# The first pair of token tiles opens with another product, and its splits, its turns and the next tokens' loads are reordered

**Profile.** How to read it: one execution, slowest core, us unless ns; L and a number is a source line. 1 busy time by engine, 2 the same in 40 slices (tenths; PEclk the granted TensorE clock), 3 DMA queues, 4 the chain that set the end, 5 groups by cost and what they waited for, 6 DMA issues and landing times.

```text
span 365.9 us, 5466 instructions
## 1 busy us (share of the span) xinstructions
PE 345.0 (94%) x1822; PEld 301.1 (82%) x1822; DVE 233.1 (64%) x497; ACT 106.7 (29%) x194; POOL 49.3 (13%) x43
## 2 busy tenths in 40 slices
PE   0999999999999989969899999999999999999995
PEld 0999998999879988848788888888888888888884
DVE  3769998994744877669557457366366366376313
ACT  3443353211520555032123123123123123123100
POOL 2000100000130000033041031031031032022000
PEclk9999999999999999989999999999999999999998
DMA  8999620203300000062604404504504404504003
GB/s 220 228 228 224 128 78 3 57 2 130 90 2 0 0 3 0 24 132 82 155 2 160 109 0 155 114 0 148 121 0 149 120 0 147 122 0 148 0 0 115
DMA packets 35160, 31.06 MB, mean 85 GB/s; under 512 B 12198, under 2 KB 31178, under 8 KB 35146
## 3 DMA queue, kind: packets, MB, share of 16 engines
q1 hardware_dynamic: 34410, 30.10, 32.3%
q10 hardware_dynamic: 736, 0.79, 0.7%
HBM read 21.29 MB, written 9.58 MB: 84 GB/s over the span
## 4 chain that ended last, share of the span: by engine, by line
PE 75%; DVE 15%; DMA 5%; ACT 1%; SPq 1%; issue 1%; ACTq 0%; DVEq 0%
PE ps L459 20%; PE ps L461 19%; PE ps L460 19%; PE ps L533 5%; PE ps L495 5%; DMA raw<-in_L_cond_W 4%; DVE turned L897 3%; PE ps L500 2%; DVE slots L919 2%; DVE w0m L914 1%; PE ps L528 1%; DVE w1g L901 1%; SPq L274 1%; DVE w0m L919 1%; DMA x_odd<-in_x 1%; DVE w1h L901 1%
## 5 line engine op out<-in xcount | busy, mean ns | idle before, releaser
L495 PE MATMUL ps<-ar_m,w1f 128*128 128x304 f32 x128 | 33.3, 338 | 0.0
L440 POOL TENSOR_TENSOR w1f<-x_turned_even,w1f 128x1024 fp32r<-128x1024 f32 x8 | 19.6, 2454 | 77.3 <-ACT w1f L690 77.3
L500 PE MATMUL ps<-ar_m,w1f 128*128 128x152 f32 x128 | 28.1, 240 | 1.5 <-DVE ar_m L919 1.5
L459 PE MATMUL ps<-w1g,w0m 128*128 128x512 f32 (+1 forms) x80 | 28.4, 355 | 0.4 <-DVE w1g L901 0.4
L459 PE MATMUL ps<-w1f,w0m 128*128 128x256 f32 x64 | 19.5, 305 | 9.7 <-DVE w0m L914 9.7
L431 POOL TENSOR_TENSOR ar_m<-a_raw,ones 128x128 fp32r<-128x128 f32 x8 | 3.9, 488 | 181.7 <-DMA a_raw<-in_L_cond_lora_As 181.7
L461 PE MATMUL ps<-w1g,w0m 128*128 128x512 f32 (+1 forms) x80 | 27.8, 347 | 0.0
L460 PE MATMUL ps<-w1g,w0m 128*128 128x512 f32 (+1 forms) x80 | 27.7, 347 | 0.0
L690 ACT ACTIVATE outs<-ps 128x512 f32<-128x512 f32 x24 | 14.3, 597 | 44.9 <-PE ps L461 37.1
L459 PE MATMUL ps<-w0m,w1f 128*128 128x512 f32 x64 | 25.5, 399 | 0.4 <-ACT outs L690 0.4
L500 PEld LDWEIGHTS ps<-ar_m,w1f 128*128 128x128 f32 x128 | 23.7, 191 | 2.0 <-DVE ar_m L919 1.7
(11 more groups left out here) (184 smaller groups left out, 908.8 us busy)
## 6 DMA issues: line engine op xcount, KB each, us to landing
out_y<-outs SPq DMA_DIRECT2D x32, 256.0 KB, 2.2
raw<-in_L_cond_W SPq DMA_DIRECT2D x58, 128.0 KB, 7.2
x_even<-in_x SPq DMA_DIRECT2D x32, 128.0 KB, 2.9
x_odd<-in_x SPq DMA_DIRECT2D x32, 128.0 KB, 3.2
b0w<-bw_scratch SPq DMA_DIRECT2D x32, 72.5 KB, 2.3
raw<-in_L_cond_W ACTq DMA_DIRECT2D x6, 128.0 KB, 4.7
bw_scratch<-bw_hi SPq DMA_DIRECT2D x1, 580.0 KB, 2.9
bw_scratch<-bw_lo SPq DMA_DIRECT2D x1, 580.0 KB, 3.9
```

Source lines behind the costliest of these rows:

```text
L440: nc.gpsimd.tensor_tensor(out=x_part(x_lo, t).rearrange("p k (b j) -> p b k j", b=4), in0=by_chunk(x_turned_blocks[t][:, :]), in1=x_part(x ...
L459: nc.tensor.matmul(out_, a_hi, b_hi, start=first, stop=False, skip_group_check=shared)
L495: return nc.tensor.matmul(bank[:, 0:A_LO.stop], hi[:, k, :], ar_m[:, k, :], start=(k == 0), stop=(k == KT - 1))
L500: nc.tensor.matmul(bank[:, AR_HI.start:A_HI.stop], lo[:, k, :], ar_m[:, k, AR_HI.start:A_HI.stop], start=False, stop=False)
```

**Starting point.**

| | before |
|---|---|
| median of 3 runs | 370.7 us |
| the profiled execution's own time | 367.68 us |
| its span | 365.9 us |
| PE busy | 345.0 us (94%) |
| DVE busy | 233.1 us (64%) |
| ACT busy | 106.7 us (29%) |
| POOL busy | 49.3 us (13%) |
| mean granted TensorE clock | 0.993 |

**Computes.**

```python
def _L0(x, adapter, W, b, lora_As, lora_Bs):          # 8 sequences x 256 tokens x 1024
    base = einsum('bti,oi->bto', x, W) + b
    h = einsum('bti,bir->btr', x, lora_As[adapter])   # one adapter of rank 16 per sequence
    return base + einsum('btr,bro->bto', h, lora_Bs[adapter]) * 2
def _L1(x, language, W, Wr, A, B):                    # 8 experts of rank 16
    base = einsum('btd,od->bto', x, W)
    logits = einsum('btd,ed->bte', x, Wr) + 5 * one_hot(language)[:, None, :]
    topw, topi = top_k(logits, 2)
    gates = sum(one_hot(topi) * softmax(topw)[..., None], axis=-2)
    h = einsum('btd,erd->bter', x, A)
    return base + 2 * einsum('bter,bte,eor->bto', h, gates, B)
x = x + _L0(x, ...)
x = x + _L1(x, ...)
```

**Patch.** In the first pair, TensorE begins with A11 B11 and sums x A0 and the router columns after it; h is turned after the S1 product, and its router part is added after A12 B21. VectorE and ScalarE split T3, T4 and all four S sums ahead of the gate, and VectorE turns the next pair's tokens between the gate and the second U sum. The loads of the next tokens wait for three split sums (even tile) and four (odd tile), in every pair; before, both waited for four. In the last pair the stores of C21 and C22 change places. The other pairs' products keep their order.

```diff
+            def store_last_pair(n):
+                store_n2(n, 0, 3, c12_done)
+                store_n1(n, 0, 0, c11_done)
+                store_n1(n, 1, 2, c21_done)
+                store_n2(n, 1, 1, c22_done)
             def fetch_pair(n):
                 s = slot_id(n)
-                sp.wait_ge(s_lo_done, 4 * n)
                 for t in range(2):
+                    sp.wait_ge(s_lo_done, 4 * n - 1 + t)
                     load_x(n, t)
...
-            store_pair(PAIRS - 1)
+            store_last_pair(PAIRS - 1)
...
# TensorE: sum_ar, turn_h and add_lora0_ar are the old lines of pair, as functions
+            def pair(n, first_pair=False):
+                if first_pair:
+                    pe.wait_ge(x_lo_done, 1)
+                    pe.wait_ge(b11_lo_done, HALF)
+                    pe.wait_ge(t4_made, 2)
+                else:
+                    sum_ar(n)
+                    pe.wait_ge(c11_done, n)
+                strassen(BANK_A, tokens(0, 0), m_part(0, HI, LO)).then_inc(p1_summed, 1)
+                if first_pair:
+                    sum_ar(n, first_pair)
+                else:
+                    turn_h(n)
...
                 strassen(BANK_C, token_sum(S1), m_part(0, HI2, LO2)).then_inc(p5_summed, 1)
+                if first_pair:
+                    turn_h(n, first_pair)
+                if not first_pair:
+                    add_lora0_ar(n)
...
                 strassen(BANK_A, tokens(0, 1), m_part(1, HI, LO), more=True).then_inc(x_used, 1)
+                if first_pair:
+                    pe.wait_ge(bias_done, 3)
+                    add_lora0_ar(n)
...
# ScalarE
-            for i in range(2):
+            for i in range(HALF):
                 last_columns_high(i)
+                if i:
+                    t_high(T4, i - 1)
+                if i == 3:
+                    s_high(0, S1)
                 lower_high(i)
-                for which in (T2, T3, T4):
-                    t_high(which, i)
-            last_columns_high(2)
-            lower_high(2)
-            t_high(T2, 2)
-            last_columns_high(3)
-            s_high(0, S1)
-            lower_high(3)
-            h_low_part(0)
+                t_high(T2, i)
+                t_high(T3, i)
             act.wait_ge(t4_lo_done, 2)
             p1_out(0)
-            h_out(0)
+            t_high(T4, 3)
             act.wait_ge(b22_lo_done, 2 * HALF)
             s_high(0, S4)
-            t_high(T2, 3)
+            h_low_part(0)
             s_high(0, S2)
+            act.wait_ge(t3_lo_done, HALF)
+            s_high(0, S3)
+            h_out(0)
             p5_out(0)
-            t_high(T3, 2)
-            t_high(T3, 3)
-            t_high(T4, 2)
-            t_high(T4, 3)
             exp_gap(0)
-            s_high(0, S3)
+            g_high(0)
             next_x(1, 0)
-            g_high(0)
             next_x(1, 1)
...
# VectorE
-            for i in range(2):
+            for i in range(HALF):
                 ar_low(i)
                 last_columns_of_t(i)
+                if i:
+                    t_low(T4, i - 1)
+                if i == 3:
+                    s_low(0, S1)
                 lower_low(i)
                 t_low(T2, i)
+                make_t4(i)
                 t_low(T3, i)
-                make_t4(i)
-                t_low(T4, i)
-            ar_low(2)
-            last_columns_of_t(2)
-            lower_low(2)
-            t_low(T2, 2)
-            ar_low(3)
-            s_low(0, S1)
+            s_low(0, S4)
             stack_h(0)
-            lower_low(3)
-            last_columns_of_t(3)
-            s_low(0, S4)
-            t_low(T2, 3)
+            t_low(T4, 3)
             s_low(0, S2)
-            make_t4(2)
-            make_t4(3)
+            s_low(0, S3)
             gate(0)
-            t_low(T3, 2)
-            t_low(T3, 3)
-            t_low(T4, 2)
-            t_low(T4, 3)
+            for t in range(2):
+                turn_x(1, t)
             dve.wait_ge(t4_lo_done, HALF)
             make_u2(0)
-            s_low(0, S3)
-            for t in range(2):
-                turn_x(1, t)
             g_low(0)
             make_s(1)
             make_u3(0)
```

More of the change, by code:

```diff
@@ L541, in on_n2, with sum_ar @@
                 return n2_of(row) if count == 4 else row.rearrange("p (a c) -> p a c", a=2)
-            def pair(n, first_pair=False):
+            def sum_ar(n, first_pair=False):
                 for t in range(2):
@@ L549, in pair, with turn_h @@
                     begin_ar(n, t, first_pair)
[L550 to L555, removed]
+            def turn_h(n, first_pair=False):
                 pe.wait_ge(h_stacked, n + 1)
@@ L562, in pair, with add_lora0_ar @@
                 last.then_inc(h_turned, 1)
+            def add_lora0_ar(n):
+                pe.wait_ge(hT_done, n + 1)
+                pe.wait_ge(b0w_in, 64 * (n + 1))
+                for t in range(2):
+                    last = nc.tensor.matmul(ps[:, BANK_AR + t, AR_LO], hT[:, t * P:(t + 1) * P], b0w[:, O:WIDE], start=False,
+                                            stop=True, skip_group_check=True)
+                last.then_inc(ar_summed, 1)
+            def pair(n, first_pair=False):
[11 more added lines that the diff above has]
+                    turn_h(n)
                 pe.wait_ge(s_lo_done, 4 * n + 1)
@@ L569, in pair @@
                 strassen(BANK_C, token_sum(S1), m_part(0, HI2, LO2)).then_inc(p5_summed, 1)
-                pe.wait_ge(hT_done, n + 1)
-                pe.wait_ge(b0w_in, 64 * (n + 1))
                 if first_pair:
-                    pe.wait_ge(bias_done, 3)
-                for t in range(2):
-                    last = nc.tensor.matmul(ps[:, BANK_AR + t, AR_LO], hT[:, t * P:(t + 1) * P], b0w[:, O:WIDE], start=False,
-                                            stop=True, skip_group_check=True)
-                last.then_inc(ar_summed, 1)
+                    turn_h(n, first_pair)
+                if not first_pair:
+                    add_lora0_ar(n)
                 pe.wait_ge(p1_copied, n + 1)
```

**Outcome.** Change in run time: -2.4%.

The changed kernel takes 360.65 us (median of 4 runs, 359.77 to 361.5) against 370.38 us for the kernel before (4 runs): a ratio of 0.9758, 95% interval 0.9732 to 0.9784, so about 9.7 us faster. In a second comparison, on one chip with the experiments, it took 360.84 us against 369.74: 0.9748, interval 0.9718 to 0.9778. The prediction of 363.6 us, with a range down to 362.3, lies above both.

What follows compares the result with a forecast made beforehand. TensorE was taken to bound the kernel almost everywhere, so only its waits could give time. Terms: -8.6 + 1.5 - 0.4, with 0.4 us left for small waits, gives -7.1 us: 363.6 us, range 362.3 to 366.0.

Steps and rivals of the forecast that it cites:

- VectorE's queue: TensorE's 3.3 us wait for the gated low part, put down to the odd tile's turning at 160.33 us ahead of it.
- the new opening: First pair opens with A11 B11 while VectorE splits the adapter columns; the 1.5 us wait should go whole.
- The new wait: TensorE waits for the first pair's stacked rows, estimated at 143.3 us, after S1 ends at 141.8: 1.5 us added.
- The stretch: First to second pair's S1 opening, 34.7 us against 27.65 one pair later: 7.1 us too many.
- small waits: Allowance of 0.4 us left in the sum for small waits.
- the end: Last pair: one store less behind the last sum, an estimated saving of 0.4 us.
- The forecast way to a slower kernel: S3 product held until tokens land, with late gate and longer stacked-row wait: 373 us; slower given 0.02.
- The gate: Gate starts some 3 us later than before; the two products behind it should still cover that.

**Why the prediction was right in its direction and too small in its size.**

**The main cause: the next pair's tokens load earlier.** The tokens' half of the change is this: the last S sum is split ahead of the gate, so that the next pair's tokens load and are turned earlier. In the kernel before, the loads of the second pair's tokens were issued at 153.5 us, after the last S sum had been split behind the second U sum, and all that the second pair needs came late. TensorE waited 3.3 us for the low part of the gated values, which stood behind the turning of these tokens on VectorE, and then ran 1.7 us worth of work more slowly, at a granted clock of 0.83 and 0.75. In the changed kernel the loads are issued at 145.8 us, and neither loss is left. With this half of the change alone the kernel took 364.06 us against 369.74; with this half alone undone it took 367.75 us against 360.84. So the tokens' half is worth 5.7 to 6.9 us, where the whole change was worth 8.9 beside these runs (369.74 to 360.84).

**VectorE's queue was named as the cause; it was where the cause showed.** The prediction said that the 3.3 us came from VectorE's queue and that the earlier load would remove it. With the gated part put ahead of the turning and the loads left late, the kernel took 369.81 us against 369.41: TensorE then waited 4.5 us for the tokens' low part instead. The remedy was forecast correctly, the place of the cause too narrowly.

**The step that failed: the new opening was put at nothing.** The prediction let 1.5 us go (A11 B11 in place of the wait for the adapter columns) and added 1.5 us for a new wait for the stacked h rows, which cancel in its sum. The waits do nearly cancel: the new one is 1.28 us, at 144.6 us. But with the tokens' half alone, without the new opening and the new last stores, the kernel took 364.06 us, 3.2 us more than the full change. Of this 0.7 us is the order of the last stores, so the opening is worth about 2.5 us beside the tokens' half. What the sum left out is the lower clock behind the wait that the opening removes. In the kernel with the tokens' half alone the granted clock is 0.70 and 0.87 in the 8 us behind that wait, which loses 1.7 us; its waits, 1.51 us for these columns and 0.70 for another split, come to 0.9 us more than the 1.28 of the full change. Together that is 2.6 us. In the kernel with the gated part put ahead of the turning the clock is 0.75 and 0.82 behind the wait for the columns, again 1.7 us lost. In both traces of the kernel before it stays at 1.00 there, so the trace that the sum was made from could not show this loss. The 1.3 us wait that the opening brings was not followed by the lower clock in any of the three traces that hold it. So the opening takes away a loss that comes and goes. With the tokens' half undone it shows less: the kernel took 367.75 us against 369.74, 0.7 us of it again the stores, and the stretch from the bias products (z) before the end of the setup to the turn of the second pair's h is 72.9 us against 73.0.

**The new wait was sized better than its working.** The prediction put the stacked rows at 143.3 us, by about eight splits of 0.60 us after 135 us; these add up to 139.9. Counted from the z products, the rows came within half a us of the forecast: at 144.6 us, in a trace whose setup is 1.7 us longer.

**The stretch was sized well.** The prediction had 8.6 us of excess and 1.5 us of new wait, a saving of 7.1 us; the two pairs of traces show 7.05 and 7.11 us. The account: before, four waits of 3.26, 1.51, 0.93 and 0.42 us and 1.7 us of lower clock, 7.8 us; after, one wait of 1.28. That leaves 0.5 us that no row names.

**The other terms of the sum.** Two smaller terms were off, on the same side. First, 0.4 us was kept back for small waits; the trace after shows none. Second, the end was put at 0.4 us and measured 0.73: in the last pair the store of C21 is now issued ahead of that of C22. The queue of the kernel before at the end:

```profile
362.60 0.38 SPq L339 DMA_DIRECT2D out_y<-outs  x1
363.03 0.47 SPq L335 DMA_DIRECT2D out_y<-outs  x1
```

and of the kernel after:

```profile
355.69 1.07 SPq L335 DMA_DIRECT2D out_y<-outs  x2
357.12 0.38 SPq L339 DMA_DIRECT2D out_y<-outs  x1
```

Before, one more store is issued behind the one that waits for the last sum. From the second pair's h turn to the end, the four traces with the old stores need 190.9 to 191.0 us and the three with the new ones 190.1 to 190.2, whether or not the tokens load early.

**One trace was read as the typical execution.** The sum was worked out from one trace and taken from the median. That trace's execution took 367.68 us, 3.0 us under the median of 370.7, which stood in the table, and lists a mean granted clock of 0.993; seven executions of the same kernel in the second comparison list 0.988 to 0.991. The one of these that was traced, at 369.25 us and 0.988, has the same stretch, but a setup 1.6 us longer, with a lower clock in it (0.71 and 0.86 from 36 to 44 us). So the first trace was an execution that lost less than most.

**What stays open.** In the traces the change is worth 7.8 to 7.9 us outside the setup, in the medians 8.9 and 9.7. The remaining 1 to 2 us lie in executions that have no trace. There the listed mean clocks differ by more than the stretch explains: by an estimate, what 0.988 to 0.991 lacks to 1.000 over 368 us is 3.3 to 4.4 us in the seven executions of the kernel before, against at most 0.4 us in the six of the changed kernel that were only timed (0.999 to 1.000); the stretch accounts for 1.7 us of it. Thirteen executions of the kernel before on another chip list 0.988 to 0.995. The two traces of the changed kernel (0.994 and 0.995) lose 1.7 us to the lower clock in the setup, for which the timed executions leave no room. This fits the missing time. Where the clock fell in the executions without a trace isn't shown, and so neither is how much of it the opening removes and how much fell in setups, which the change does not touch.

**The forecast way to a slower kernel** was that the S3 product would wait for the tokens that are turned ahead of the second U sum. It did not come: TensorE has no wait there. The margin is small, as the second U sum ends at about 154.8 us and the A22 T4 product ahead of S3 T3 at about 156.3. The gate was forecast some 3 us later; counted from the z products it began 1.2 us later (at 145.18 us before and 148.03 after).

The lower clock is seen in the matmuls themselves: in the kernel with the tokens' half alone those of A11 B11 start 0.43 us apart at 139 us, and 0.23 us apart from 141.2 on, the levels of 1.2 and 2.4 GHz. The Trainium skill's page "TensorE: Matmul & The Clock Gate" (section "What's actually happening") says that a gate sets TensorE's clock by how busy it has lately been, at one of two rates. The traces agree: the clock fell behind waits, and the matmuls show two rates.

**What to carry to other kernels.**

Where the next load goes into space that an operand of the present step still holds, do that operand's last reader early, ahead of work whose result is needed later. When a wait looks like a matter of order on one engine, ask what the next engines would wait for if the order were mended; here mending it left a wait of 4.5 us in another place, where 3.3 us had been. And before a sum from one trace is taken from a median, compare the traced execution's own time and granted clock with those of the other executions: 3 us lay between that time and the median, and a wait that costs its own length in one trace cost 1.7 us more in others.

**What was not expected of the hardware.**

The same wait of 1.5 us for the adapter columns was followed by the lower clock in two traces (1.7 us lost each) and by none in two others. The 3.3 us wait was followed by it in all three traces that hold it. In the setup, a wait of 2.0 to 2.4 us for a split of W1 was followed by it in all five traces that hold one, and a wait of 1.2 us in the one trace that holds it was not.

VectorE's S sums slow down while GpSimd splits tokens. The timeline of the kernel before, VectorE:

```profile
162.59 2.75 DVE L1017 TENSOR_TENSOR s_sum<-s_sum,x_turned_even 128x512 f32<-128x512 f32 x1
165.27 2.89 DVE L1018 TENSOR_TENSOR s_sum<-x_turned_even,x_turned_odd 128x512 f32<-128x512 f32 x1
168.08 0.68 DVE L1020 TENSOR_TENSOR s_sum<-x_turned_even,s_sum 128x512 f32<-128x512 f32 x1
```

and GpSimd:

```profile
161.97 2.83 POOL L440 TENSOR_TENSOR w1f<-x_turned_even,w1f 128x1024 fp32r<-128x1024 f32 x1
164.75 2.86 POOL L440 TENSOR_TENSOR w1f<-x_turned_odd,w1f 128x1024 fp32r<-128x1024 f32 x1
```

Sums of one shape take 2.75 and 2.89 us beside GpSimd's subtractions and 0.68 us alone, and each slow one ends some 0.5 us after a subtraction. The Trainium skill's page "SBUF — State Buffer" (section "Who interferes with whom") says that a VectorE instruction with two inputs in SBUF contends with a GpSimd instruction that reads SBUF, and that such contention is an exclusive lock. The trace agrees: the slow sums end only after the subtractions do. In the changed kernel the same pair of slow sums, 2.79 and 2.90 us, lies beside products that TensorE has in hand, and TensorE does not wait for it.
